# Order of the scales between the gate-up and down products, and the engine that makes the last results

## The diff under test

The reciprocals of the last tile and the cap on tiles 2 to 15 (before in `other_reciprocals`, after the first rounding) move ahead of the first rounding; GpSimd waits for all scales before it divides tile 1, and no longer waits between that division and its first `times_scale_h`. In the first pair `times_scale_h` of both tiles comes before the division of tile 2. `h_lower(0, 0, 0)` moves into the work on the outliers of the first pair, after its fourth step. The product of two constants in `H_OUT` is made in the gate-up stage. The last two results are made by one VectorE instruction each, out of PSUM, in place of one of ScalarE and one of GpSimd.

```diff
+        W_DOWN_T2 = sc[:, 27:28]
@@ GpSimd
             def down_pass(ii):
                 more = ii + 1 < PAIRS
                 times_scale_h(ii, 0)
+                if ii == 0:
+                    times_scale_h(0, 1)
                 if more:
                     over_scale(ii + 1, 0)
-                times_scale_h(ii, 1)
                 if ii > 0:
+                    times_scale_h(ii, 1)
                     final(ii - 1, 0)
                     final(ii - 1, 1)
                 if more:
                     over_scale(ii + 1, 1)
 
-            pool.wait_ge(h_scales, 1)
-            pool.wait_ge(h_divided[0], 1)
+            pool.wait_ge(h_scales, 3)
             over_scale(0, 1)
-            pool.wait_ge(h_scales, 3)
             for ii in range(PAIRS):
                 down_pass(ii)
-            for u in range(2):
-                final(PAIRS - 1, u)
@@ ScalarE
             h_hi(PAIRS - 1, 1, 1)
-            for u in range(2):
-                y_scaled(PAIRS - 1, u)
@@ VectorE
             scale_x(0, 1)
+            tt(W_DOWN_T2, W_DOWN[:, 1:2], T2, ALU.mult)
             a_lower(0, 0)
...
-            ch_last.mark(ts(rc_tmp, h_blk[:, (TILES - 1) * HB:TILES * HB], 1e-30, None, ALU.max))
+            ch_last.step(ts(rc_tmp, h_blk[:, (TILES - 1) * HB:TILES * HB], 1e-30, None, ALU.max))
+            ch_last.step(nc.vector.reciprocal(rc_tmp, rc_tmp))
...
             wv.step(ts(H_C1, H_RG, 1.0 / FP8_MAX, None, ALU.mult))
-            wv.step(ts(H_OUT, H_G, W_DOWN[:, 1:2], None, ALU.mult))
-            ts(H_OUT, H_OUT, T2, None, ALU.mult)
+            ts(XG[:, (TILES - 1) * P + RCP:(TILES - 1) * P + RCP + HB], rc_tmp, FP8_MAX, None, ALU.mult).then_inc(h_inverted, 1)
+            ts(H_OUT, H_G, W_DOWN_T2, None, ALU.mult)
             ts(h_blk[:, :], h_blk[:, :], H_C1, SCALE_FLOOR, ALU.mult, ALU.max).then_inc(h_scales, 1)
             dve.wait_ge(h_scales, 2)
-
-            def other_reciprocals():
-                hb, hr = h_blk[:, (TILES - 1) * HB:TILES * HB], XG[:, (TILES - 1) * P + RCP:(TILES - 1) * P + RCP + HB]
-                ch_last.step(nc.vector.reciprocal(rc_tmp, rc_tmp))
-                ts(hr, rc_tmp, FP8_MAX, None, ALU.mult).then_inc(h_inverted, 1)
-                dve.wait_ge(h_inverted, TILES)
-                ts(rcp[:, 2:TILES, :], rcp[:, 2:TILES, :], H_LIM, None, ALU.min).then_inc(h_scales, 1)
+            dve.wait_ge(h_inverted, TILES)
+            ts(rcp[:, 2:TILES, :], rcp[:, 2:TILES, :], H_LIM, None, ALU.min).then_inc(h_scales, 1)
@@ VectorE, round_outliers
                 ch.step(ts(s2, inv, SCALE_FLOOR, None, ALU.max))
+                if ii == 0:
+                    h_lower(0, 0, 0)
                 ch.step(nc.vector.reciprocal(inv, s2))
@@ VectorE, the down stage
             for ii in range(PAIRS):
                 round_h(ii, 0)
-                if ii == 0:
-                    other_reciprocals()
-                else:
+                if ii > 0:
                     h_lower(ii - 1, 0, 1)
                 round_h(ii, 1)
                 if ii > 0:
                     h_lower(ii - 1, 1, 1)
-                h_lower(ii, 0, 0)
+                    h_lower(ii, 0, 0)
                 round_outliers(ii)
                 h_lower(ii, 1, 0)
             for u in range(2):
                 h_lower(PAIRS - 1, u, 1)
+            for u in range(2):
+                dve.wait_ge(y_done[u], 2 * PAIRS)
+                dve.wait_ge(x1_loaded[u], PAIRS * 16)
+                stt(xg[u][:, :], PS[:, 6 + u, :], H_OUT, xg[u][:, :], ALU.mult, ALU.add).then_inc(out_ready[u], 1)
```

## What the kernel has to compute

```python
def _quant_act(x2d, reorder_index, select_num):
    g = jnp.maximum(jnp.max(jnp.abs(x2d)) / GSCALE_DIV, 1e-08)
    xr = (x2d / g)[:, reorder_index]
    normal = _fp8_block_qdq(xr[:, :n])      # scale of each 16 values, fp8 rounding
    outl = xr[:, n:]                        # the last 128 columns
    q1 = _fp8_block_qdq(outl)
    q2 = _fp8_block_qdq(outl - q1)
    return jnp.concatenate([normal, q1, q2], axis=1), g
...
gate = A @ Wg.T * g
up = A @ Wu.T * g
h = silu(gate) * up
Am, gm = _quant_act(h, ri_mid, SELECT)
y = Am @ Wd.T * gm
...
x = x + tanh(g_ffn[0]) * y
```

## Where the time went without the edit

| | before |
|---|---|
| time, median of 3 runs | 757.77 us |
| the profiled execution: its own time / span of its trace | 757.94 us / 756.0 us |
| TensorE busy | 623.1 us (82%) |
| VectorE busy | 615.7 us (81%) |
| ScalarE busy | 370.6 us (49%) |
| GpSimd busy | 327.6 us (43%) |
| chain that ended last, by engine | PE 40%, DVE 30%, issue 12%, ACT 8%, POOL 4%, DMA 3% |
| last gate-up product ends | 592.56 us |
| first transposes of the down stage start | 609.61 us |
| first down product starts | 614.04 us |
| a pair in the middle of the down stage (630.3 to 647.3 us) | 17.0 us, TensorE busy 16.81, VectorE 15.07, GpSimd 12.13 |

### One profiled run, no edit

One profiled execution on the slowest core, in us unless ns is written; L12 is line 12 of the kernel. 1 busy time (PEld: TensorE's weight loads), 2 busy tenths in 40 slices (PEclk: granted clock), 3 DMA queues, 4 the chain that ended last, 5 costly groups with the idle time before them and its releaser, 6 DMA issues.

```text
span 756.0 us, 13388 instructions
## 1 busy us (share of the span) xinstructions
PE 623.1 (82%) x4492; PEld 361.1 (48%) x4492; DVE 615.7 (81%) x1104; ACT 370.6 (49%) x483; POOL 327.6 (43%) x339
## 2 busy tenths in 40 slices
PE   2633487899898988755999999999999369999996
PEld 2532353464555455553555555555555135555553
DVE  1989896799999999877778887888785788888882
ACT  1645478999999998842132212221221124343331
POOL 7977503556565655623211111121110157777751
PEclk9655598999999999977999999999999769999999
DMA  6972811223232222371300000000000001111122
GB/s 238 378 308 79 297 40 26 76 60 87 59 87 59 87 66 69 101 242 41 107 1 0 0 0 0 0 0 0 1 29 1 0 0 57 57 57 55 58 70 70
DMA packets 36344, 55.99 MB, mean 74 GB/s; under 512 B 6368, under 2 KB 20704, under 8 KB 36304
## 3 DMA queue, kind: packets, MB, share of 16 engines
q1 hardware_dynamic: 31648, 37.19, 15.7%
q0 software_dynamic: 4656, 18.29, 6.7%
HBM read 30.94 MB, written 18.22 MB: 65 GB/s over the span
## 4 chain that ended last, share of the span: by engine, by line
PE 40%; DVE 30%; issue 12%; ACT 8%; POOL 4%; DMA 3%; SPq 1%; DVEq 1%; POOLq 0%; ACTq 0%
PE PS L1006 21%; PE PS L1065 9%; DVE H L1498 4%; DVE mixed L1472 2%; POOL H L563 2%; ACT H L1194 2%; DVE XG L1807 2%; DVE XG L1808 2%; PE PS L1052 1%; PE PS L816 1%; DVE w_gu L1421 1%; ACT PS L1321 1%; DVE H L1378 1%; SPq L439 1%; DVE H L1491 1%
## 5 line engine op out<-in xcount | busy, mean ns | idle before, releaser
L1006 PE MATMUL PS<-w_gu,mixed 128*128 128x464 f16 (+1 forms) x1152 | 229.9, 359 | 4.1 <-DVE mixed L1693 3.2
L1006 PEld LDWEIGHTS PS<-w_gu,mixed 128*128 128x128 f16 x1152 | 112.3, 98 | 113.6 <-issue 9.8
L1065 PE MATMUL PS<-w_down,qa_all 128*128 128x512 f16 (+1 forms) x352 | 105.7, 382 | 3.6 <-DVE mixed L1847 2.5
L588 POOL TENSOR_TENSOR H<-H 128x1024 f16<-128x1024 f32 x32 | 76.5, 2389 | 52.7 <-ACT H L1200 49.3
L638 POOL TENSOR_TENSOR qa_all<-qa_all,a_blk 128x512 f32<-128x512 f32 x16 | 16.9, 1058 | 159.7 <-DVE qa_all L1617 159.7
L1472 DVE TENSOR_REDUCE mixed<-PS 128x2 f32<-128x1024 f32 x64 | 77.9, 1217 | 9.6 <-PE PS L816 5.6
L1282 ACT ACTIVATE mixed<-PS,sc 128x464 f32<-128x464 f32 (+1 forms) x48 | 30.6, 637 | 94.3 <-PE PS L1006 94.3
L1194 ACT ACTIVATE H<-PS 128x1024 f32<-128x1024 f32 x64 | 65.7, 1027 | 11.2 <-PE PS L841 10.5
L1700 DVE SCALAR_TENSOR_TENSOR H<-PS,sc,mixed 128x464 f32 (+3 forms) x48 | 33.3, 694 | 43.3 <-ACT mixed L1282 43.3
L1200 ACT CAST H<-H 128x1024 f16<-128x1024 f32 x64 | 67.1, 1048 | 1.5
L860 PEld LDWEIGHTS PS<-mixed,H 128*128 128x128 f16 x1536 | 54.3, 99 | 28.1 <-issue 23.8
(11 more groups left out here) (205 smaller groups left out, 1182.1 us busy)
## 6 DMA issues: line engine op xcount, KB each, us to landing
H<-h_blk SPq DMA_DIRECT2D x192, 32.0 KB, 1.9
wt_scratch<-H SPq DMA_DIRECT2D x10, 512.0 KB, 9.0
H<-in_x SPq DMA_DIRECT2D x16, 256.0 KB, 6.1
qa_all<-in_ctx_in SPq DMA_DIRECT2D x16, 256.0 KB, 2.7
x_scratch<-H SPq DMA_DIRECT2D x16, 256.0 KB, 2.0
xt_scratch<-H SPq DMA_DIRECT2D x16, 256.0 KB, 2.8
xg<-x_scratch SPq DMA_DIRECT2D x16, 256.0 KB, 2.7
out_y<-xg SPq DMA_DIRECT2D x16, 256.0 KB, 2.0
```

What stands on the lines that cost most here:

```text
L588: nc.gpsimd.tensor_tensor(p_lo[slot], p32[half], p_hi[slot], ALU.subtract).then_inc(p_lower_ready[half], 1)
L1006: last = nc.tensor.matmul(PS[:, 2 * w + slot, 0:w_n], a[u][:, jt * P:(jt + 1) * P], b[:, cc:cc + w_n], start=(k == 0), stop=(k == 3 * NT - 1))
L1065: last = nc.tensor.matmul(PS[:, 6 + u, :], a[u][0:r, it * P:(it + 1) * P], b[0:r, it * N:(it + 1) * N], start=(it == 0 and k == 0), stop=( ...
```

## A guess before measuring

The prediction took the pairs as bound by TensorE (16.81 of 17.0 us) and the change as acting only on two TensorE-idle stretches: 0.4 + 0.1 - 1.3 = -0.8 us, so 757.0 us from 757.77, between 755.0 and 759.5 us.

## Measured

Faster: a run takes 0.56% less time than it did.

| | before | after |
|---|---|---|
| time, median of 16 runs each | 759.12 us | 754.61 us |
| ratio after / before, 95% interval | | 0.9944 [0.9928, 0.996] |
| the profiled execution: its own time / span | 757.94 / 756.0 us | 755.51 / 753.6 us |
| TensorE, VectorE, ScalarE, GpSimd busy | 623.1, 615.7, 370.6, 327.6 us | 624.1, 615.0, 368.6, 324.8 us |
| first rounding starts, from the last gate-up product's end | 9.47 us | 8.40 us |

What follows compares the result with a forecast made beforehand.

Steps and rivals of the forecast that it cites:

- 0.4 us more at the handover: Handover from gate-up to down: the first down product comes 0.4 us later, the transposes' gain turning into VectorE work.
- 0.1 us more for a constant: The product of two constants, made in the gate-up stage, adds about 0.1 us.
- 1.3 us less at the end: End after the last product: ScalarE's 0.69 us and GpSimd's 1.26 us become one VectorE instruction of about 0.7 us.
- Within 1%: Whole kernel: time within 1% of before, given a chance of 0.95.
- the direction: Whole kernel: faster, by 0.8 us in sum.
- The failed step of the handover: Handover: the cap (0.85 us) and about 0.3 us of reciprocal come first, so the first rounding starts some 1.2 us later.
- Four steps of the work on the outliers: Handover, first pair: four outlier steps, 1.3 us, precede VectorE's lower half, which ends near 614.3 instead of 613.9 us.
- The transposes gain more than the product: Handover: TensorE's first transposes come 0.7 us sooner, but the first product 0.4 us later.
- The rival that I priced at 761 us: Handover: tile 2's division ends near 616 instead of 612.06 us; if the next pair waits, 4 us pass on; no separate chance.
- The failed step of the end: End, 750.26 to 752.29 us: two instructions become one on VectorE, 1.3 us less, with nothing counted behind the last result.

## Looking back

### Why the prediction was wrong

The change moved the scales of the activations ahead of GpSimd's division at the handover from the gate-up to the down products, and gave the last two results to VectorE. I predicted 757.0 us, 0.8 us less than before: 0.4 us more at the handover, 0.1 us more for a constant, 1.3 us less at the end. Measured were 754.61 us against 759.12 us, a ratio of 0.9944 [0.9928, 0.996] or about 4.2 us less; 754.61 us lies below the range of 755.0 to 759.5. "Within 1%" was right. So was the direction, but at the handover by luck: there I had forecast a loss, and it was a gain.

**The main cause** is two waits that I had not seen. At the handover VectorE's scaling of the block maxima had stood still 2.0 us behind a division on GpSimd; without that wait the first down product came 2.0 us sooner, where I had added 0.4 us, though about 1.0 us of it was lost again to TensorE's lower clock. At the end the span had waited 1.2 us for GpSimd's last drain, behind the store; 2.5 us came off where I had 1.3.

**The failed step of the handover**: I said that the cap on the reciprocals and a part of the last tile's reciprocal, moved ahead of the first rounding, would make that rounding start some 1.2 us later. It started 1.07 us earlier (8.40 us after the last gate-up product, against 9.47). The items that I added came to 0.92 us; what I had wrong was the scaling of the block maxima on VectorE ahead of them, 2.92 us before, which I took as a fixed length. It was 0.93 us of work and 2.0 us of standing still behind GpSimd's division, which had begun 0.34 us earlier. The trace of before had both instructions side by side, and a neighbour to compare with: the cap, the same kind of operation on 1204 elements, took 0.85 us. Changing in the kernel before only the wait that lets GpSimd divide early cut the scaling to 0.93 us and brought the first product 1.97 us forward. Putting that wait back into the changed kernel made it 3.08 us and cost 2.15 us at the first product. With the wait back in place the rest of my sum can be read too: the first rounding started 1.09 us later than before, where I had said 1.2, and the first product came 0.11 us later, where I had said 0.4. So the gain is the parting of these two instructions; the reordering that the change spends most lines on gives next to nothing further at the first product (19.51 us with the one wait alone, 19.44 us with all of it).

The Trainium skill, "SBUF — State Buffer", section "Who interferes with whom", says that a tensor_scalar which runs on both of VectorE's ports and a GpSimd instruction exclude each other for the whole instruction: "Whoever issues first gets the shared pair for the whole instruction; the other **fully blocks** (not throttle)." The traces agree: in all three in which the division began first, VectorE's scaling ended 0.73 or 0.74 us after it, and the division kept its length (2.53 to 2.55 us, against 2.54 us undisturbed). That this scaling runs on both ports is not itself seen in a trace.

**Steps that held.** Four steps of the work on the outliers now come before VectorE's lower half for the first product: 1.3 us predicted, 1.36 us in the trace (610.12 to 611.48 us), and they do hold up the product; with the lower half ahead of them it came 1.09 us sooner. The transposes gain more than the product: 3.1 us against 2.0 us. The 0.1 us for the constant stays open: its instruction took 0.15 us, in the gate-up stage, whose end moves by more than that from trace to trace. The rival that I priced at 761 us, the next pair waiting for the later divisions, did not arise: GpSimd's two divisions ran from 612.11 to 617.13 us, and ScalarE took up the next tile at 620.02 us, as its own order has it.

**What the lower clock took back.** The product came 2.04 us sooner and the second transposes only 0.89 us. The twelve products between them ran wholly at 1.2 GHz (granted 0.50, 5.07 us) instead of half (granted 0.65, 3.92 us). In the traces of the four kernels whose first product comes after 19.4 to 19.5 us they took 4.89 to 5.07 us, and in the three where it comes after 21.5 to 21.6 us 3.92 to 4.19 us; but with the lower half first, where it comes after 18.35 us, 4.21 us. That earlier work met the lower clock for longer is thus seen in four traces, but not that it must. The Trainium skill, "TensorE: Matmul & The Clock Gate", section "What's actually happening", says that the number of matmuls at the lower clock varies between runs of one kernel; one traced execution of each kernel can't show that here, so the size of what is taken back stays open at about 1 us.

**The failed step of the end**: I said that ScalarE's 0.69 us and GpSimd's 1.26 us would become one VectorE instruction, 1.3 us less, and left nothing for what follows the last result. The 1.3 us held: the stretch from 750.26 to 752.29 us became one instruction of 0.75 us. But the span didn't end with the store: GpSimd's program ends with a drain that lasts 3.5 us behind its last operation, and because GpSimd made the last result, that drain came last, 1.4 us after the store was seen done. With GpSimd out of the end, it ran beside the products, and the span ended 1.2 us sooner behind the store. With the old handover and only the last two results moved to VectorE, the kernel took 2.3 us less (0.8 to 3.7), and its trace shows 3.30 us from the last result's first instruction to the end instead of 5.74. A bare wait that holds GpSimd until the last result, with nothing to do, lengthened the end from 3.26 to 4.67 us. The chain of the kernel before ended in a piece of 1.30 us on GpSimd's sequencer (from 750.99 us), on the line of the instructions behind the kernel's own; I did not ask what it was.

**What the traces do not explain.** From the last gate-up product on they account for 3.25 us of the 4.2 us (3.0 to 5.5), and the new handover and the new end, each run alone, together for a ratio of 0.9953. The rest is within the uncertainty: the runs of the kernel before had a median of 759.12 us beside the changed kernel, and of 757.71 and 757.77 us beside the other kernels told of here.

### What to carry to other kernels

Before a duration is put into a sum, compare it with the same operation elsewhere in the trace, per element; one that is three times too long may hold a wait inside it, as here, and the engine that started just before it on the same on-chip memory is the first to suspect. When VectorE has a short operation on the critical path and GpSimd a long one that nobody needs yet, try letting VectorE's go first. And look at what each engine's program does behind its last operation, and let the one that takes longest to end finish early: here that is GpSimd, and merely waiting on it at the end cost 1.4 us.

### What the runs showed of the hardware

- A VectorE tensor_scalar of 128x1376 f32 takes 0.93 us with GpSimd idle and 2.92 to 3.08 us when a GpSimd tensor_tensor of 2.5 us starts 0.2 to 0.34 us before it. VectorE's rounding instructions, which read one operand from PSUM and one from on-chip memory, ran at 1.58 to 1.59 us with GpSimd working beside them or not.
- The drain at the end of GpSimd's program lasts 3.50 us after an idle time and 4.82 us including the last operation. It lay at the end of the span in the traces in which GpSimd made or waited for the last result. The Trainium skill, "VectorE: DVE Perf Modes", section "The DRAIN you can't avoid", gives the drains around a kernel as about 12 ns on all engines; the measurement decides: here the last ones are 13 ns on SyncE only, and 0.79 us on VectorE, 0.56 us on ScalarE and 2.53 us on TensorE in the kernel after.
- TensorE's first twelve products after the idle stretch took between 3.92 and 5.07 us in eight traces, by how many of them fell at the lower clock.
